# A recommendation tower on one core: second embedding buffer, remainders by accumulating transfers, head and tail reordered

**Profile.** The page is one execution under the profiler, slowest core; times in us unless marked ns, Lnnn a source line. Parts: engine busy times, 40 slices in busy tenths (PEclk is TensorE's granted clock), DMA queues, the critical chain, the costliest instruction groups (busy, mean ns, idle before and its releaser), DMA issues.

```text
span 2352.0 us, 25188 instructions
## 1 busy us (share of the span) xinstructions
PE 2223.9 (95%) x8008; PEld 1356.6 (58%) x8008; DVE 1863.8 (79%) x1818; ACT 1388.4 (59%) x1521; POOL 2077.6 (88%) x844
## 2 busy tenths in 40 slices
PE   0799999999999999999999999999999999999998
PEld 0365566655565555665556556565565555666664
DVE  1688788887888787888888878888878878888881
ACT  1465576556655566655766557555666556665652
POOL 6599998999889898999989999899988999988882
PEclk9999999999999999999999999999999999999999
DMA  2111111111111111111111121121111111111110
GB/s 72 41 48 51 55 41 56 48 52 53 42 50 54 47 47 52 46 55 51 43 47 55 47 59 42 43 59 48 47 54 43 51 56 45 51 44 47 48 45 9
DMA packets 73045, 114.10 MB, mean 49 GB/s; under 512 B 18177, under 2 KB 18817, under 8 KB 72898
## 3 DMA queue, kind: packets, MB, share of 16 engines
q1 hardware_dynamic: 64706, 103.88, 14.1%
q0 software_dynamic: 8192, 8.40, 2.0%
HBM read 11.56 MB, written 0.00 MB: 5 GB/s over the span
## 4 chain that ended last, share of the span: by engine, by line
POOL 62%; issue 27%; PE 8%; DVE 1%; ACT 1%; POOLq 0%; DMA 0%; DVEq 0%; ACTq 0%
POOL low L240 51%; POOL land L226 9%; POOL land L246 2%; PE misc L292 2%; PE ybank L383 1%; PE acc L304 1%; PE acc L300 1%; PE acc L301 1%; PE acc L349 1%; DVE raw L534 1%; ACT parts L389 1%; PE ybank L287 0%; PE acc L310 0%; ACT high L412 0%; POOLq L239 0%
## 5 line engine op out<-in xcount | busy, mean ns | idle before, releaser
L240 POOL TENSOR_TENSOR low<-raw,high 128x1536 fp32r<-128x1536 f32 x512 | 1768.1, 3484 | 142.9 <-ACT high L412 140.8
L412 ACT CAST high<-raw 128x1536 fp32r<-128x1536 f32 x512 | 757.8, 1480 | 147.6 <-DVE raw L534 134.8
L300 PE MATMUL acc<-high,w2h 128*128 128x512 f32 x1536 | 769.1, 501 | 0.0
L534 DVE TENSOR_TENSOR raw<-ybank,xr 128x1536 f32<-128x1536 f32 x384 | 651.0, 1750 | 4.5 <-DMA xr<-xr 0.5
L301 PE MATMUL acc<-high,w2l 128*128 128x512 f32 x1536 | 606.5, 395 | 0.0
L304 PE MATMUL acc<-low,w2h 128*128 128x512 f32 x1536 | 447.6, 399 | 27.4 <-POOL low L240 27.4
L292 PE MATMUL misc<-whole,w1t 128*128 128x512 f32 x1024 | 464.8, 596 | 5.6 <-DVE whole L480 5.6
L528 DVE TENSOR_TENSOR misc<-ybank,bsb 24x512 f32<-24x512 f32 x128 | 89.8, 702 | 367.1 <-ACT bsb L418 314.0
L301 PEld LDWEIGHTS acc<-high,w2l 128*128 128x128 f32 x1536 | 289.8, 189 | 137.5 <-issue 91.4
L300 PEld LDWEIGHTS acc<-high,w2h 128*128 128x128 f32 x1536 | 289.8, 189 | 135.3 <-issue 91.3
L436 ACT ACTIVATE xr<-misc 64x512 f32<-64x512 f32 x256 | 151.6, 592 | 351.2 <-PE misc L292 348.1
(11 more groups left out here) (47 smaller groups left out, 1239.9 us busy)
## 6 DMA issues: line engine op xcount, KB each, us to landing
xr<-xr SPq DMA_DIRECT2D x128, 224.0 KB, 2.5
xr<-xr SPq DMA_DIRECT2D x128, 192.0 KB, 2.6
xr<-xr SPq DMA_DIRECT2D x128, 160.0 KB, 2.5
xr<-xr SPq DMA_DIRECT2D x128, 96.0 KB, 2.4
xr<-xr SPq DMA_DIRECT2D x128, 64.0 KB, 2.4
land<-in_tbl,idxs POOLq DMA_INDIRECT x256
xr<-xr SPq DMA_DIRECT2D x128, 32.0 KB, 2.4
raw<-in_W SPq DMA_DIRECT2D x1, 768.0 KB, 7.0
```

The lines of the kernel that those rows point to most:

```text
L240: nc.gpsimd.tensor_tensor(low[:, k, :, :], raw[:, k, :, :], high[:, k, :, :].bitcast(F32), ALU.subtract)\
L300: nc.tensor.matmul(psum, w2h[:, k * WIDE + a, :], high[:, k, a, :], start=False, stop=False)
L412: nc.scalar.copy(high[:, k, :, :], raw[:, k, :, :]).then_inc(s_high, 1)
L534: nc.vector.tensor_tensor(raw[:, k, :, :], ybank[:, 1:YS, :], thrice(xr[:, parity, k + 1, :]), ALU.mult)\
```

**Old kernel.**

| what | value |
|---|---|
| median of 3 runs | 2356.47 us (2356.09 to 2356.92) |
| the profiled execution, its own time | 2353.8 us |
| its span | 2352.0 us |
| TensorE busy | 2223.9 us (95%) |
| VectorE busy | 1863.8 us (79%) |
| ScalarE busy | 1388.4 us (59%) |
| GpSimd busy | 2077.6 us (88%) |
| stack copy of ScalarE, once per chunk | 128 times, first start 67.8, last 2274.9 us |
| granted TensorE clock, as a share of full speed | 0.998 |

**Task.**

```python
def _cin_layer(h, h0, W, b):
    Wr = W.reshape(W.shape[0], h.shape[1], h0.shape[1])
    x = einsum('bhd,bmd,ohm->bod', h, h0, Wr) + b[None, :, None]
    return relu(x)

e = stack([tbl_0[ids[:, 0]], ..., tbl_31[ids[:, 31]]], axis=1)   # 1024 x 32 x 64
x1 = _cin_layer(e, e, W1, b1)                                    # 128 outputs
x2 = _cin_layer(x1[:, :64], e, W2, b2)                           # 128 outputs
z = sum(concatenate([x1[:, 64:], x2], axis=1), axis=-1)
h = relu(concatenate([z, dense_ctx], axis=1) @ W_top1 + b_top1)
h = relu(h @ W_top2 + b_top2)
y = h @ W_top3
```

**Modification.** The gathers go to `land` and no longer share it with the cutting: one transfer moves the whole tile from `land` to a second buffer `emb` in chunk 8. The gathers stand in fifteen of the sixteen chunks, 17 of them for the next tile after the move and 15 in the chunks before it. The remainders of all chunks but the first quarter of the first tile are no longer formed by GpSimd's subtractions: ScalarE writes the negated top halves to `neg1` (`neg2`), and an accumulating transfer adds them to `emb`. ScalarE's copies to `parts` are spread over twelve chunk slots. For the first tile only a quarter is cut ahead of the chunks, with VectorE's subtractions. The first four steps of the dense tower stand inside the last chunk, and the next two no longer wait for the last sums. Semaphore declarations and the removed lines of longer passages are left out below.

```diff
--- before.py
+++ after.py
@@ -50,10 +50,15 @@
 ROT_DONE = 16 * 2
...
 QD = D // QUARTERS
-GATHERS = range(1, 11)
-FIRST_AT, REST_AT = (11, 11, 13, 14), (11, 11, 13, 14)
-MID_AT, REST2_AT = (12, 12, 14, 15), (12, 12, 14, 15)
-LAST_AT = (13, 13, 15, 16)
+
+SHARES = (2, 2, 3, 2, 2, 2, 2, 0, 3, 1, 3, 1, 3, 2, 2, 2)
+MOVE_AT = 8
+FIRST_SHARE = sum(SHARES[MOVE_AT:])
+NEG1_AT, ADD1_AT, NEG2_AT, ADD2_AT = (8, 9), 9, 11, 11
+PARTS_AT = {10: ((0, 0),), 12: ((1, 0),), 13: ((2, 0), (0, 1)), 14: ((1, 1),), 15: ((2, 1),),
+            0: ((0, 2),), 1: ((1, 2),), 2: ((2, 2),), 3: ((0, 3),), 4: ((1, 3),), 5: ((2, 3),)}
+HALF_F = FIELDS // 2
 MT1, MT2 = TOP1 // P, TOP2 // P
 HALF = 512
@@ -75,6 +80,11 @@
+MLP = list(mlp_steps())
+EARLY = MT1
+EARLY_SECOND = MT1 + MT2
+
 def dlrm_tower(nc, dense, ids, tables, W_top1, b_top1, W_top2, b_top2, W_top3,
                W1a, W1b, W2, b2, identity, select, out):
@@ -87,8 +97,14 @@
         land = sb("land", [P, FIELDS, D])
-        land_top = land[:, :, :].rearrange("p f d -> p (f d)").bitcast(BF16)\
-            .rearrange("p (f d two) -> p f d two", f=FIELDS, two=2)
+        emb = sb("emb", [P, FIELDS, D])
+        neg1 = sb("neg1", [P, FIELDS, D], BF16)
+        neg2 = sb("neg2", [P, FIELDS, D], BF16)
+
+        def top(tile, f):
+            return tile.rearrange("p f d -> p (f d)").bitcast(BF16).rearrange("p (f d two) -> p f d two", f=f, two=2)[:, :, :, 1]
+
+        emb_top = top(emb[:, :, :], FIELDS)
         parts = sb("parts", [P, D, PARTS, FIELDS], BF16)
         ident = sb("ident", [P, P])
@@ -122,6 +138,7 @@
         w2s = raw[:, 1, :, :].rearrange("p s n -> p (s n)")[:, 0:SPLITS * CIN].rearrange("p (j o) -> p j o", o=CIN)
+        head_rest = [raw[:, 3, i, :].rearrange("p (f d) -> p f d", f=FIELDS) for i in range(2)]
         sel32 = raw[0:PARTS * FIELDS, 2, :, :].rearrange("p s n -> p (s n)")[:, 0:(YS + 1) * P]\
             .rearrange("p (j n) -> p j n", n=P)
@@ -213,18 +232,31 @@
-            with sp.Fori(0, CHUNKS, 2) as c:
-                rotate(c, 0)
-                rotate(c + 1, 1)
+            def move(t):
+                sp.wait_ge(s_gath, t * (16 * FIELDS) + 16 * FIELDS)
+
+                sp.dma_start(emb[:, :, :], land[:, :, :]).then_inc(s_emb, 16)
+
+            for g in range(PER_TILE):
+                rotate(g, g % 2)
+                if g == MOVE_AT:
+                    move(1)
+            with sp.Fori(1, TILES - 1) as t:
+                for g in range(PER_TILE):
+                    rotate(t * PER_TILE + g, g % 2)
+                    if g == MOVE_AT:
+                        move(t + 1)
+            for g in range(PER_TILE):
+                rotate(CHUNKS - PER_TILE + g, g % 2)
             sp.wait_ge(s_act, 2 * (MT1 + MT2 + 1))
             sp.dma_start(out.rearrange("b o -> o b"), ysb[0:1, :]).then_inc(s_out, 16)
...
         def _(pool):
-            def gather(f):
+            def gather(f, to=land):
                 nc.gpsimd.indirect_dma_start(
-                    land[:, f, 0:D], None, tables[f],
+                    to[:, f, 0:D], None, tables[f],
                     bass.IndirectOffsetOnAxis(idxs[:, f:f + 1].bitcast(U32), 0)).then_inc(s_gath, 16)
@@ -234,53 +266,92 @@
+            def add_negative(neg, done):
+                nc.gpsimd.dma_start(emb[:, :, :].rearrange("p f d -> p (f d)"), neg[:, :, :].rearrange("p f d -> p (f d)"),
+                                    accum_op=ALU.add).then_inc(done, 16)
+
             def low_part(c, k):
                 n = c * GROUPS + k
...
+            def iteration(c, g, t, now=True, later=True):
+                if now and later and g == MOVE_AT:
+                    next_rows(t + 2)
                 for k in range(GROUPS):
+                    if k == GROUPS - 1:
+                        if now and later and g == MOVE_AT:
+                            pool.wait_ge(s_emb, (t + 1) * 16)
+                        if now and g == ADD1_AT:
+                            pool.wait_ge(s_neg1, (t + 2) * 2)
+                        if now and g == ADD2_AT:
+                            pool.wait_ge(s_neg2, (t + 2) * 2)
                     low_part(c, k)
-                if t is None:
-                    return
-                if g in GATHERS:
-                    i = g - GATHERS[0]
-                    for f in range(i * FIELDS // len(GATHERS), (i + 1) * FIELDS // len(GATHERS)):
+                if now and g == ADD1_AT:
+                    add_negative(neg1, s_add1)
+                if now and g == ADD2_AT:
+                    add_negative(neg2, s_add2)
+                if now and (g < MOVE_AT or later):
+                    before = sum(SHARES[MOVE_AT:g]) if g >= MOVE_AT else FIRST_SHARE + sum(SHARES[:g])
+                    for f in range(before, before + SHARES[g]):
                         gather(f)
-                for q in range(QUARTERS):
-                    if g == REST2_AT[q]:
-                        rest_part(s_mid, s_rest2, t + 1, q)
-                    if g == REST_AT[q]:
-                        rest_part(s_first, s_rest, t + 1, q)
...
             pool.wait_ge(s_idx, 16)
...
             for f in range(FIELDS):
+                gather(f, to=emb)
+            next_rows(1)
+            for f in range(0, 8):
                 gather(f)
-            for q in range(QUARTERS):
-                rest_part(s_first, s_rest, 0, q)
-                rest_part(s_mid, s_rest2, 0, q)
+            pool.wait_ge(s_neg1, 2)
+            add_negative(neg1, s_add1)
+            for f in range(8, 12):
+                gather(f)
+            pool.wait_ge(s_neg2, 2)
+            add_negative(neg2, s_add2)
+            for f in range(12, FIRST_SHARE):
+                gather(f)
             for g in range(PER_TILE):
-                iteration(g, g, t=0)
-            with pool.Fori(1, TILES - 1) as t:
+                iteration(g, g, 0)
+            with pool.Fori(1, TILES - 2) as t:
                 for g in range(PER_TILE):
-                    iteration(t * PER_TILE + g, g, t=t)
+                    iteration(t * PER_TILE + g, g, t)
+            for g in range(PER_TILE):
+                iteration(CHUNKS - 2 * PER_TILE + g, g, TILES - 2, later=False)
             with pool.Fori(CHUNKS - PER_TILE, CHUNKS) as c:
-                iteration(c, None)
+                iteration(c, None, None, now=False)
+
+        def pe_dense(pe, n):
+            _, half, layer, m, needed = MLP[n]
+            if needed > 0:
+                pe.wait_ge(s_act, needed)
+            if layer == 1:
+                cols = slice(half * HALF, (half + 1) * HALF)
+                terms = [(wt1[:, k, m * P:(m + 1) * P], z[:, cols]) for k, z in enumerate((za, zb))]
+            elif layer == 2:
+                terms = [(wt2[:, k, m * P:(m + 1) * P], h1[:, k, :]) for k in range(MT1)]
+            else:
+                terms = [(wt3[:, k:k + 1], h2[:, k, :]) for k in range(MT2)]
+            rows = 1 if layer == 3 else P
+            for k, (weights, values) in enumerate(terms):
+                done = nc.tensor.matmul(ybank[0:rows, n % YS, :], weights, values,
+                                        start=(k == 0), stop=(k == len(terms) - 1))
+            done.then_inc(s_mm, 1)
+
+        def act_dense(act, n):
+            _, half, layer, m, _needed = MLP[n]
+            act.wait_ge(s_mm, n + 1)
+            if layer == 3:
+                nc.scalar.copy(ysb[0:1, half * HALF:(half + 1) * HALF], ybank[0:1, n % YS, :]).then_inc(s_act, 1)
+            else:
+                to, bias = (h1, bt1) if layer == 1 else (h2, bt2)
+                nc.scalar.activation(to[:, m, :], ybank[:, n % YS, :], ACT.Relu,
+                                     bias=bias[:, m:m + 1]).then_inc(s_act, 1)
...
         def pe_iteration(pe, c, g, t):
+            final = isinstance(c, int) and c == CHUNKS - 1
             parity = g % 2
@@ -309,6 +380,11 @@
                 use_split(c - 1, GROUPS - 1, last=True)
+            if final:
+                pe.wait_ge(s_top, 16 * 8)
+                pe.wait_ge(s_za, TILES // 2)
+                pe.wait_ge(s_zb, TILES // 2)
+                pe_dense(pe, 0)
             if live(c + 1):
                 if live(c):
@@ -320,6 +396,9 @@
                 use_split(c, 0)
+            if final:
+                pe.wait_ge(s_raw, c * GROUPS + 3)
+                pe_dense(pe, 1)
             if live(c + 2):
                 chunk = (g + 2) % PER_TILE
@@ -334,6 +413,8 @@
                 use_split(c, 1)
+            if final:
+                pe_dense(pe, 2)
             if live(c + 2):
                 pe.wait_ge(s_stack, c + 3)
@@ -349,6 +430,8 @@
                 use_split(c, 2)
+            if final:
+                pe_dense(pe, 3)
...
         @block.tensor
@@ -365,41 +448,31 @@
+            for n in range(EARLY, len(MLP)):
+                if n == EARLY_SECOND:
+                    pe.wait_ge(s_za, TILES)
+                    pe.wait_ge(s_zb, TILES)
+                pe_dense(pe, n)
+
+        def negate(act, out, t, done, ready, half):
```

(87 more changed lines are left out.)

**Estimate beforehand.** Two engines, TensorE and GpSimd, were taken to bound the kernel. 2356.5 - 27 (steady part) - 9 (head) - 11 (tail) = 2309 us; with slightly steadier chunks 2305 us, range 2280 to 2335.

**After the run.** Run time went down by 3.0%.

The changed kernel takes 2284.76 us (median of 4 runs, 2284.48 to 2285.55) beside 2356.28 us of the kernel before in the same set of runs: the ratio is 0.9697, 95% interval 0.9680 to 0.9714. The time fell by 71.5 us; the span of the profiled execution fell by 69.3 us, from 2352.0 to 2282.7 us.

The account below looks back on a forecast made before the run.

Parts of the forecast that it names:

- the steady part: Chunks between head and tail: remainders off GpSimd and gathers spread, so most of TensorE's 27.4 us wait goes; 27 us gained.
- slightly steadier chunks: Whole kernel: an extra allowance beyond the three summed gains, taking the forecast from 2309 to 2305 us.
- the 8 us of remainder subtractions per tile: GpSimd, each tile: taken off it against two accumulating transfers of 1.2 us issue each; GpSimd falls from 271 to 266 us.
- The head: Before the first chunk: only one quarter cut, stack copy 17 us earlier, about 8 us taken back; gain 9 us.
- The tail: Kernel end: 8.67 us of first-layer matmuls move before the last GpSimd wait, second layer's fill part of a gap; gain 11 us.
- The way to slower: Moves and accumulations collide with rotations, or ScalarE waits: 4 us each over 21, net 37 us slower, 2393 us; slower 0.07.

**Why the prediction was right, and where its sizes were off.**

**The outcome and its main cause.** The prediction was 2305 us in a range of 2280 to 2335, with 0.90 for faster; measured were 2284.8 us, near the fast end of the range. The kernel got 71.5 us faster, and 47.7 us of the 69.3 that the traces gained are in the steady part. The cause there is that GpSimd no longer holds TensorE up in a run of full chunks. Before, ten chunks in a row held three or four gathers each, 17.44 or 18.69 us of GpSimd's time against the 16.84 us that TensorE needs. Now the gathers stand in fifteen chunks, at most three in one, and a full chunk (17.55 us) has a light one behind it (16.07 us). That is shown by two runs. With the gathers alone put back into ten chunks, the changed kernel took 2318.4 us, 33.6 us more. With GpSimd's remainder subtractions alone put back, in place of the accumulating transfers, it took 2286.5 us, 1.75 us more.

**The steady part: mechanism right, the term mis-sized.** The prediction said that GpSimd's mean would fall from 16.9 to 16.6 us per chunk and that most of TensorE's recorded 27.4 us of waiting for it would go. It put 27 us on that, and 4 more on "slightly steadier chunks". From TensorE's first matmul on a rounded group to the end of tile 7 the traces gained 47.7 us (6.0 in tile 0, 41.7 in tiles 1 to 6), 16.7 more than that. The step that failed was to take TensorE's recorded wait as the size of the gain. In this stretch its idle time of all kinds fell by 28.3 us, and its busy time fell by another 19.4 us with the same matmuls, so records of matmuls that stood in a slower pipeline had been counted as work. The Trainium skill, in "Perfetto Trace Analysis", section "Identifying the Most-Contended Engine", says that matmul busy share is no good measure of how near TensorE is to its limit, because pipelined matmuls look smaller in a trace. This trace agrees that it is no good measure, though by the opposite error: the same 994 matmuls of a tile looked longer while they were held up, 273.14 us busy before and 270.71 us after.

The profile before held a better measure in the lengths of its tiles, numbered 0 to 7. The last tile, which gathers nothing, took 270.3 us, and tile 1, which gathers and has no turn of the loops ahead of it, 276.4: 6.1 us for each of seven tiles is 43 us. Tiles 2 and 6 took 283.2 and 283.1 us and not the 280.1 of their neighbours, as GpSimd stood still for 3.35 us ahead of one gather in each. The first of them:

```profile
768.58 0.95 POOL L226 DMA_INDIRECT land<-in_tbl,idxs  x1 [3.35 <-issue]
```

No such stand is in the changed kernel's trace, which makes 6 us more, 49 in all beside 47.7 measured. The prediction also had about 17.9 us of GpSimd for each of the ten chunks beside about 17.0 of TensorE, and did not follow that up: 0.9 us in ten chunks of seven tiles would have been an estimate of 63 us, too much, as those chunks took 17.44 and 18.69 us and part of the lateness was made up. (Its 266 us per tile after the change should be 265 by its own terms, 271 - 8.3 + 2.4.)

**The share of the remainders.** The prediction named the 8 us of remainder subtractions per tile first among what the change takes off GpSimd. They were worth nothing by themselves: the kernel before with those subtractions left out took 2355.4 us beside 2356.0 us, while GpSimd worked 53.6 us less and stood idle ahead of its `low` subtractions for 54.7 us more. A mean over a whole tile, 271 us against 266, mixes chunks in which GpSimd has more to do than TensorE with chunks in which it waits. The remainders stood behind the gathers, in chunks that GpSimd finished faster than TensorE (15.76 us from one first subtraction to the next, with two of them).

**The head: first half right, loss too high.** The prediction said that the first stack copy (ScalarE's copy of the first chunk's transposed parts) would move 17 us, from 67.8 to about 51 us, and that 8 us would be lost again to negations, to the first accumulation and to 17 more gathers: 9 us gained. The copy came at 50.59 us, 17.2 us earlier. The changed kernel's head, in order of time:

```profile
50.59 0.58 ACT L525 COPY stack<-misc 96x512 bf16<-96x512 bf16 x1 [0.81 <-PE misc L411]
51.07 2.00 ACT L460 ACTIVATE neg<-emb 128x1024 bf16<-128x1024 bf16 x2
...
57.13 1.01 POOL L270 DMA_DIRECT2D emb<-neg  x1
...
64.70 2.00 ACT L460 ACTIVATE neg<-emb 128x1024 bf16<-128x1024 bf16 x2
...
67.01 0.97 POOL L270 DMA_DIRECT2D emb<-neg  x1 [3.71 <-ACT neg L460]
...
74.49 13.77 POOL L276 TENSOR_TENSOR low<-raw,high 128x1536 fp32r<-128x1536 f32 x4
...
79.24 0.80 PE L371 MATMUL acc<-high,w2h 128*128 128x512 f32 x1
```

The accumulation issued at 57.13 us had landed when ScalarE wanted it at 64.70 us, so ScalarE did not wait. GpSimd did start its first subtraction late, at 74.49 us, but TensorE's first matmul on a rounded group does not need it: it came at 79.24 us instead of 93.75, 14.5 us earlier. Only 2.7 of the 17.2 us were lost, where 8 had been forecast. In the kernel with the gathers put back into ten chunks, which has eight of those 17 fewer in the head, it came at 79.13 us, so they cost next to nothing there.

**The tail: right cause, one step wrong.** The prediction was 11 us: the first four dense steps, 8.67 us, would move in front of the last wait for GpSimd at no cost, and the next two would fill part of a gap of 2.7 us. The gain was 7.1 us. The kernel before, TensorE at the end:

```profile
2307.64 0.96 PE L304 MATMUL acc<-low,w2h 128*128 128x512 f32 x3 [0.80 <-POOL low L240]
...
2311.08 0.97 PE L304 MATMUL acc<-low,w2h 128*128 128x512 f32 x3 [0.21 <-POOL low L240]
2314.75 2.04 PE L383 MATMUL ybank<-za,wt 128*128 128x512 f32 x2 [2.69 <-DVE zb L506]
2316.58 1.67 PE L383 MATMUL ybank<-zb,wt 128*128 128x512 f32 x2
...
2324.18 7.13 PE L383 MATMUL ybank<-whole,wt 128*128 128x512 f32 x16 [0.78 <-ACT whole L469]
```

The changed kernel, the chain of waits at the end:

```profile
2250.51 1.72 PE ybank L339 x4
2252.22 0.86 PE acc L381 x2
...
2254.48 0.70 PE acc L375 x3
2255.19 22.62 PE ybank L339 x52
```

After the last split matmul 12.2 us were saved: the gap, a wait of 0.78 us, and the four steps of 8.67 us, whose first matmuls, right behind that gap, ran slower: the mean granted clock from 2312.1 to 2323.4 us was 0.85 of full speed (a mix of 1.2 and 2.4 GHz). But the last chunk had only 0.80 + 0.21 us of waiting for the four steps to go into. They take 4 x 1.72 = 6.9 us there, and from the first split matmul (one on a rounded group or on `low`) of TensorE's last chunk to its last one the time grew from 13.5 to 18.6 us. 12.2 - 5.1 = 7.1 us. The failed step is that work put ahead of a wait is free: here it was so only for about as long as the wait.

**The way to slower** that the prediction named was that the moves and accumulations, three a tile, hold up the rotations (SyncE's transfers that make the rotated copies `xr`), or that ScalarE waits for a slow accumulation. VectorE's wait for rotated copies is 0.5 us in both kernels, though the transfers grew from 114 to 138 MB, and the rotations land in the same 2.4 to 2.6 us. It did not happen, and the 37 us of loss that it was priced at did not come.

**What stays open.** With the gathers back in ten chunks the loss was 33.6 us, head and tail together gained 21.6, and the remainders at most 1.75. Some 14 us of the 71.5 belong to none of these. About 6 of them are the two tiles of the kernel before in which GpSimd stood still for 3.35 us ahead of a gather. That stand came again, in the same two tiles, with the remainder subtractions left out, and once with the remainder subtractions put back (3.26 us), but never in the changed kernel or with its gathers in ten chunks. No run shows what causes it. The rest is 1.3 us per tile by which ten full chunks cost more at places 1 to 10 than at places 13 to 6 of the next tile. No run isolates that.

**What to carry to other kernels.**

Compare the engines chunk by chunk, not by their mean over a tile: work taken off an engine brought nothing here in chunks in which it had time to spare, and spreading work brought a gain that removing work elsewhere did not. To size the gain, look for two stretches of the same profile that differ in the burden alone (here the last tile, 270.3 us, and tile 1, 276.4) and take the difference of their lengths. A tile behind a loop turn, 280.1 us, would have given 9.8 us per tile, 69 us in all, far more than the 47.7 that came; TensorE's recorded wait, 27.4 us, gave little more than half. Work moved ahead of a wait was free here only for about as long as that wait lasted.

**What the runs showed of the hardware.**

An accumulating transfer of 1024 KB within on-chip memory (counted on its float32 side; bfloat16 added to float32) occupied GpSimd for 0.97 us and landed 5.9 us after issue (16 of them, 5.7 to 6.3); the plain move of 1024 KB on SyncE's queue landed in 4.4 us. By the fit in the Trainium skill, "DMA: Bandwidth & Descriptors", section "Anatomy of one DMA — SWDGE (gpsimd) path", a transfer of that size from GpSimd would take an estimated 4.4 us; the accumulating one took 1.5 us more, and the measurement decides.

In the changed kernel five of the tiles take 274.1 to 274.3 us and two, tiles 1 and 7, 270.3 to 270.4. The five, tiles 2 to 6, are those that begin with a turn of the loops of TensorE, VectorE and ScalarE. In each of them, about 13 us in, VectorE stood still for 1.9 to 2.2 us, put down to issue; the first is at 602.30 us:

```profile
602.30 0.69 DVE L564 TENSOR_TENSOR whole<-ybank,bsb 128x512 f32<-128x512 f32 x1 [2.13 <-issue]
```

The kernel before has the same stands in the same five tiles (1.9 to 2.2 us), and its tile 1 is 3.6 to 3.8 us shorter than tiles 3 to 5. So about 3.7 us a turn come with the loops, in either kernel, and they are most of the time above TensorE's pace that is left. No run unrolls the loops, so that the turn is the cause is argued and not shown.
